# A gated delta-rule layer on one core: the two halves of the triangular merge issued together at each level

## The diff under test

Only the list ORDER is changed; each stage does what it did. `v0 v1`, `m0 m1`, `y0 y1`, `a0 a1`, `xa0 xa1` and so on now stand in pairs, at each of the three levels; `conv4` stands between `v5` and `y4`, and `gram1` behind `solve0`. TensorE's order in the part that changes was

```diff
--- before.py
+++ after.py
@@ -331,17 +331,17 @@
 
 ORDER = """
 tapa1+ conv0+ conv_r0+ tapb1+ am2++ conv3+ core_r3+++ tapc1+ conv2+ scaty++ tapa0+ silu1+ project3+++ tapb0+ gap2+
-conv_r3+ tapc0+ queries0+ silu0+ tapa3+ v0++ tapb3+ yz+ conv_r2+ v1++ tapa2+ dexp0+ y0++ project_r3+++ m0++
-qsq0+ conv5+ gap3+ tapc3+ v2++ dexp1+ tapb2+ keys1+ silu3+ tapc2+ ds0++ y2++ a0++ conv_r5+ xa0++ keys0+ scatx++ loadwo+++ m2++
-m1++ nscal+ gram0+ tapa5+ silu2+ v4++ tapb5+ a2++ y1++ xb0++ ds1++ keys_r1+ tapc5+ y4++ a1++ queries1+ keys_r0+ row2+
-mt0+ factor0++ v3++ m4++ at0+ solve0++ xa1++ ksq0+ tapa4+ conv4+ oz0++ a4++ tapb4+ y3++ qsq1+ st0++ update0++ row3+
-loadw++ o0++ m3++ corev0++ output0++ tapc4+ dl0++ mt1+ gram1+ rhs1++ ksq1+ recall1++ am3++ mt2+ gram2+ conv_r4+ nl0+ v5++
-dexp2+ nl1+ gath+ ds2++ nl2+ gram3+ dexp3+ mt3+ solve1++ a3++ at1+ recallq1++ oz1++ nl3+ dl1++ conv6+ xb1++ m5++
-update1++ st1++ factor1++ row0 at2+ square0++ conv7+ tapa7+ silu4+ y5++ rhs2++ corev1++ recall2++ silu5+ o1++
-output1++ at3+ qs1++ tapb7+ core0++ factor2++ conv_r7+ row1 tapa6+ solve2++ tapc7+ conv_r6+ recallq2++ tapb6+ a5++
-oz2++ gate3+ lane0+ core_r0++ lane1+ update2++ tapc6+ dl2++ output2++ corev2++ lane2+ gathr+ qs2++ vals0+ lane3+
-project0++ st2++ square1++ oz3++ lane4+ recall3++ gate_r3+ o2++ recallq3++ square2++ lane5+ core1++ factor3++ vals_r0+
-silu7+ vals1+ lane6+ silu6+ lane7+ gate0+ corev3++ rhs3++ core_r1++ solve3++ lane8+ qs3++ project1++
+conv_r3+ tapc0+ queries0+ silu0+ tapa3+ v0++ v1++ tapb3+ yz+ conv_r2+ tapa2+ dexp0+ project_r3+++ m0++ m1++ qsq0+
+conv5+ gap3+ tapc3+ dexp1+ tapb2+ keys1+ silu3+ tapc2+ y0++ y1++ ds0++ conv_r5+ silu2+ a0++ a1++ xa0++ xa1++ keys0+
+scatx++ loadwo+++ v2++ v3++ m2++ m3++ gram0+ nscal+ tapa5+ tapb5+ ds1++ y2++ y3++ keys_r1+ a2++ a3++ xb0++ xb1++
+queries1+ keys_r0+ tapc5+ row2+ v4++ v5++ conv4+ mt0+ m4++ m5++ factor0++ y4++ y5++ a4++ a5++ solve0++ gram1+ at0+
+ksq0+ tapa4+ oz0++ tapb4+ qsq1+ st0++ update0++ row3+ loadw++ o0++ corev0++ output0++ tapc4+ dl0++ mt1+ rhs1++ ksq1+
+recall1++ am3++ mt2+ gram2+ conv_r4+ nl0+ dexp2+ nl1+ gath+ ds2++ nl2+ gram3+ dexp3+ mt3+ solve1++ at1+ recallq1++
+oz1++ nl3+ dl1++ conv6+ update1++ st1++ factor1++ row0 at2+ square0++ conv7+ tapa7+ silu4+ rhs2++ corev1++ recall2++
+silu5+ o1++ output1++ at3+ qs1++ tapb7+ core0++ factor2++ conv_r7+ row1 tapa6+ solve2++ tapc7+ conv_r6+ recallq2++
+tapb6+ oz2++ gate3+ lane0+ core_r0++ lane1+ update2++ tapc6+ dl2++ output2++ corev2++ lane2+ gathr+ qs2++ vals0+
+lane3+ project0++ st2++ square1++ oz3++ lane4+ recall3++ gate_r3+ o2++ recallq3++ square2++ lane5+ core1++ factor3++
+vals_r0+ silu7+ vals1+ lane6+ silu6+ lane7+ gate0+ corev3++ rhs3++ core_r1++ solve3++ lane8+ qs3++ project1++
 project_r0++ gap0 output3++ gate_r0+ lane9+ lane10+ putx+ core2++ dl3++ vals_r1+ gate1+ yl+ am0+ lane11+ gate2+
 lane12+ square3++ vals3+ o3++ core_r2++ am1+ project_r1++ project2++ gate_r1+ vals_r3+ puty+ vals2+ scal gate_r2+
 conv1 gap1 vals_r2+ conv_r1 core3++ project_r2++
```

## The computation

```python
def step(St, inp):                       # once per token
    q_t, k_t, v_t, g_t, b_t = inp
    St = St * jnp.exp(g_t)[..., None, None]
    v_old = jnp.einsum('bhk,bhkv->bhv', k_t, St)
    delta = (v_t - v_old) * b_t[..., None]
    St = St + k_t[..., None] * delta[:, :, None, :]
    o = jnp.einsum('bhk,bhkv->bhv', q_t, St)
    return (St, o)
...
mixed = jax.nn.silu(_causal_conv1d(hidden_states @ w_qkv, conv_w))
q, k, v = jnp.split(mixed, [KDIM, 2 * KDIM], axis=-1)
q = _l2norm(q.reshape(Bb, Ss, HK, DK))
k = _l2norm(k.reshape(Bb, Ss, HK, DK))
...
core = core * jax.lax.rsqrt(var + EPS) * norm_weight
core = core * jax.nn.silu(z)
return core.reshape(Bb, Ss, VDIM) @ w_out
```

## The kernel as it stood

| what | value |
|---|---|
| time, median of 3 (lowest to highest) | 1561.65 us (1558.96 to 1563.76) |
| the profiled execution | 1560.53 us, span 1558.7 us |
| busy TensorE, VectorE, ScalarE, GpSimd, whole span | 93%, 70%, 51%, 48% |
| the same, 458 to 516 us (inside the delta stage) | 57.40, 48.53, 40.85, 38.24 of 58 us |
| granted TensorE clock there | 1.00 |
| queries0 of two heads running | start at 480.17 and 542.90 us, 62.7 us apart |
| gram1 (four matmul records on TensorE) | 0.87 us from its start to the next stage's |

### One profiled run, no edit

One profiled execution on the slowest core, in us unless ns is written; L12 is line 12 of the kernel. 1 busy time (PEld: TensorE's weight loads), 2 busy tenths in 40 slices (PEclk: granted clock), 3 DMA queues, 4 the chain that ended last, 5 costly groups with the idle time before them and its releaser, 6 DMA issues. The chain is left out here.

```text
span 1558.7 us, 31096 instructions
## 1 busy us (share of the span) xinstructions
PE 1450.6 (93%) x10256; PEld 1053.1 (68%) x10256; DVE 1098.7 (70%) x2693; ACT 800.4 (51%) x2367; POOL 751.5 (48%) x1035
## 2 busy tenths in 40 slices
PE   3689999999999999999999999987998999988996
PEld 2358777777787777877877778775554545555675
DVE  5579889789898897898988988964544444445345
ACT  1547667758666677576766775743110233331121
POOL 0536675675666756757667567545001012223232
PEclk8889999999999999999999999999999777698999
DMA  1221130112211302122113021110211900001413
GB/s 44 75 67 28 48 74 22 54 41 55 54 28 48 74 22 54 33 62 54 29 47 74 22 54 33 28 20 1 88 31 42 363 1 1 1 1 38 143 52 115
DMA packets 128653, 82.67 MB, mean 53 GB/s; under 512 B 92304, under 2 KB 110992, under 8 KB 128368
## 3 DMA queue, kind: packets, MB, share of 16 engines
q1 hardware_dynamic: 125152, 73.46, 17.2%
q0 software_dynamic: 2256, 6.18, 1.1%
q10 hardware_dynamic: 1088, 1.05, 0.2%
HBM read 62.90 MB, written 17.74 MB: 52 GB/s over the span
## 5 line engine op out<-in xcount | busy, mean ns | idle before, releaser
L903 DVE SCALAR_TENSOR_TENSOR dr_acc<-dr_pp,dr_wh,dr_acc 128x509 f32<-128x509 f32 (+2 forms) x384 | 277.8, 744 | 67.2 <-ACT dr_acc L763 61.3
L1122 PE MATMUL dr_pp<-xnT,dr_wh 128*128 128x512 f32 x512 | 241.2, 605 | 10.7 <-DMA dr_wh<-in_w_head 5.4
L718 POOL TENSOR_TENSOR dr_ds<-dr_dl,dr_hs 128x512 f32<-128x512 f32 x48 | 50.6, 1054 | 228.4 <-ACT dr_dl L866 228.4
L1122 PEld LDWEIGHTS dr_pp<-xnT,dr_wh 128*128 128x128 f32 x512 | 93.8, 193 | 94.3 <-issue 76.1
L763 ACT ACTIVATE dr_acc<-dr_pp,dr_wh 128x512 f32<-128x512 f32 x128 | 86.4, 691 | 105.7 <-PE dr_pp L1122 101.7
L1277 PE MATMUL dr_pp<-dr_wo,xn 128*128 128x256 f32 x512 | 121.3, 380 | 4.1 <-issue 4.1
L1154 PE MATMUL dr_pp<-dr_wh,xnT 128*128 128x256 f32 x512 | 121.6, 387 | 0.0
L1277 PEld LDWEIGHTS dr_pp<-dr_wo,xn 128*128 128x128 f32 x512 | 93.4, 190 | 21.3 <-issue 11.4
L1154 PEld LDWEIGHTS dr_pp<-dr_wh,xnT 128*128 128x128 f32 x512 | 97.5, 195 | 13.6 <-issue 1.0
L1947 POOL TENSOR_SCALAR_AFFINE_SELECT at_pT<-at_pT 128x128 f32<-128x128 f32 x128 | 36.1, 292 | 143.3 <-ACT at_pT L2094 142.3
L730 POOL TENSOR_TENSOR xn<-xn,dr_zs 128x512 f32<-128x512 f32 x64 | 81.6, 1274 | 44.6 <-DVE xn L1097 44.6
(11 more groups left out here) (291 smaller groups left out, 3621.8 us busy)
## 6 DMA issues: line engine op xcount, KB each, us to landing
dr_rows<-gt_rows SPq DMA_DIRECT2D x64, 256.0 KB, 3.8
dr_wh<-in_w_head SPq DMA_DIRECT2D x16, 776.0 KB, 5.9
ex_w<-in_moe SPq DMA_DIRECT2D x18, 608.0 KB, 13.1
dr_wo<-in_w_out SPq DMA_DIRECT2D x16, 256.0 KB, 2.8
dr_sorted_x<-ex_zero SPq DMA_DIRECT2D x1, 3999.0 KB, 29.9
so_xt<-dr_sorted_x SPq DMA_DIRECT2D x3, 1032.0 KB, 10.2
m_w<-in_moe SPq DMA_DIRECT2D x8, 384.0 KB, 3.0
dr_blocks_l<-dr_nl SPq DMA_DIRECT2D x128, 16.0 KB, 1.7
```

What stands on the lines that cost most here:

```text
L903: ins = dve.scalar_tensor_tensor(acc[q][:, back:], flat(ps)[:, 0:S - back], wh[at.ps][:, col:col + 1], acc[q][:, back:], ALU.mult, ALU.add)
L1122: mm = pe.matmul(flat(ps), wh[at.ps][:, w0:w0 + P], k.xnT[:, kt, b * S:(b + 1) * S], start=(kt == 0), stop=(kt == KT - 1))
```

## Measured

Slower: a run takes 14.1% more time than it did.

| | before | after |
|---|---|---|
| time, median of 4 | 1562.7 us | 1775.27 us (1769.63 to 1783.34) |
| ratio to before, 95% interval | | 1.1405 [1.1356, 1.1453] |
| the profiled execution, its span | 1560.53, 1558.7 us | 1783.34, 1781.6 us |
| granted TensorE clock, mean over the span | 0.952 | 0.925 |
| one head, from queries0 to the next queries0 | 480.17 to 542.90: 62.73 us | 492.67 to 568.45: 75.78 us |

The kernel is 14% slower. The two heads of the table differ by 13.05 us. From the first queries0 to the fifteenth, fourteen steps, a head takes 62.40 us on average before (62.33 to 62.84) and 76.75 us after (75.15 to 78.64), 14.35 us more each: 201 of the 223 us between the two profiled executions lie there, in the steady part of the delta stage.

The account below looks back on a forecast made before the run. TensorE, busy in about 99% of the delta stage, was taken as the bound. Waits of 4.7 us less gains of 1.0 gave +3.7 us a head; 3.4 was taken, or 54 us: 1615 us, range 1582 to 1638.

Parts of the forecast that it names:

- merge chain: Delta stage: y4, a4, solve0, dl0, ds0, update0; only gram1 (0.87 us) now stands between solve0 and update0.
- update0 would wait 2.9 us for ds0: TensorE stands ready at about 3.4 us from y4's start, ds0 ends at 6.3: a wait of 2.9 us.
- 0.4 us at solve0: A smaller wait of TensorE at solve0 on the copies a4: 0.4 us a head.
- the waits for X before a second product and for the state at recall2: The wait on X, 0.25 us a head, goes, and a similar one at recall2.
- later waits where rhs1 and the transposes follow closely: Smaller waits of TensorE where rhs1 and the transposes follow closely: about 0.6 us more a head.
- The 0.8 us at v4 and v5: TensorE waits 0.8 us at v4 and v5, as a2 and a3 are eight copies in a row behind y3.
- six groups instead of eight: Merge products run in two fewer groups between full-width products, at 0.3 us a switch: 0.6 us a head gained.

## Looking back

### Why the kernel became 14% slower, and where the prediction fell short

**The direction was right, the size was not.** 1615 us was forecast, in a range of 1582 to 1638; 1775.3 us was measured. The forecast added 3.4 us to each of 16 heads. Measured over fourteen of them, a head takes 76.75 us on average instead of 62.40, 14.35 more.

**The step that failed: the list of TensorE's waits was not complete.** It followed the data of the merge chain alone (copies, transposes, solve, update). It left out the PSUM banks. Four banks go round among convolutions, transposes and grams. The transposes of queries1 take the bank that conv5 filled, and its last tap, tapc5, gives it back. With both halves paired, VectorE does tapc5 only behind eight transposes (xa0 and xa1), two other taps and twelve transposes (xb0 and xb1), a row that it worked off without a recorded wait from 501.90 to 509.72 us; the last twelve alone are 3.8 us. So TensorE stood 5.39 us in each head before queries1. This is the main cause; the forecast had it at nothing. With tapc5 moved ahead of those transposes and the pairs kept, the kernel took 1686.1 us, 89 us of the 213 back. In the kernel before, where nothing is paired, tapc5 moved 3.33 us later gave a wait of 3.33 us and cost 92 us (1651.4 us). Both point at one operation of 0.75 us. Before the change queries1 began 0.05 us behind its end, as in the runs in which it waited for it (0.05 to 0.06), so there was no slack to use up. The same ring gave a second wait that the forecast lacked, 1.45 us at conv5 for tapc3, which now stands behind m0 and m1; with tapc3 alone put first the kernel took 1764.1 us, 11 us less, as half of the wait came back one stage on, at the transposes keys1 (0.71 us).

**The clock was left out too.** While TensorE waits those 5.39 us its granted clock falls from full to 0.50, that is from 2.4 to 1.2 GHz, and in the head at 493 us it was still 0.50 over the next 2.95 us of work. queries1, v4, v5 and conv4 then took 5.06 us from start to start instead of the 3.58 of the kernel with tapc5 moved, and 6.41 in the next head. The page "TensorE: Matmul & The Clock Gate" of the Trainium skill, Part 1, says that the gate passes half or all of the pulses according to how busy the array has been recently; the trace agrees, with 1.00 ahead of the wait and 0.50 at its end.

**What the forecast had right.** It said that update0 would wait 2.9 us for ds0, since ScalarE has the copies a4 and a5 and the sums of squares ksq0 and qsq1 to do before dl0: 2.86 us in the trace. It said 0.4 us at solve0: 0.40. It said that the waits for X before a second product and for the state at recall2 would go: 0.25 and 0.34 us, gone.

**Two smaller terms were off.** About 0.6 us was put down for later waits where rhs1 and the transposes follow closely. The later waits were recall1 0.76, solve1 0.24, solve2 0.45 and a transpose of values 0.42, 1.87 us together; recall1, which waited for st0, is the largest. The 0.8 us at v4 and v5 did not appear: a3 ended at 506.8 us, while TensorE still stood before queries1 (the wait ended at 510.56).

**The gain it took off was about half there.** The forecast credited 0.6 us a head for running the merge products in six groups instead of eight. From each start to the next, less the waits and at full clock, these products took 9.10 us of a head before and 8.78 after (v4 and v5 taken from the run with tapc5 moved ahead): 0.3 us less. In the head as a whole it does not show, since stages ahead of a wait read longer (gram1 1.03 instead of 0.87 us, output0 1.05 instead of 0.89): with tapc5 moved ahead and the clock full, a head less its waits is 62.1 us, against 61.9 in most heads before.

**The sum of one head.** In the head at 493 us the waits are 1.45 + 5.39 + 0.40 + 2.86 + 0.76 + 0.24 + 0.45 + 0.42 = 11.97 us. With 1.5 at the slow clock, and less 0.6 of waits that went, that is 12.9 of its 13.05 us. Over the fourteen heads the waits average 11.8 us against 0.4 before, 11.4 of the 14.35; the other 3.0 are mostly slow clock, which differs from head to head.

**The waits behind the first are not free to remove.** dl0 moved ahead of the sums of squares took the wait at update0 from 2.86 to 0.94 us, and the kernel became slower, 1805.1 us: st0, VectorE's copy of the state that recall1 needs, stands behind two taps that wait for conv_r4, at the end of the same row on ScalarE, so recall1 waited 3.46 us and then ran at half clock. With tapc5, tapc3 and dl0 all moved ahead the kernel took 1693.2 us. With conv_r4 moved ahead of the sums as well, that wait at recall1 went, but the scale factors that GpSimd works out from the sums (nscal) held up VectorE's nl1 by 2.97 us, conv7 waited 1.95 us, and the kernel took 1709.4 us. Pairing leaves a4, a5, twelve sums, dl0 and conv_r4 in one row on ScalarE right behind y5, with only solve0 and gram1 of TensorE's work to cover it. That this row holds the rest of the loss is argued from where the waits fall: every order tried here keeps it, and no run shortened it. Whether some other order of the paired kernel reaches 1560 us stays open: the best of the five orders with pairs kept took 1686.1 us. The places of conv4 and gram1 were not tried alone.

### What to carry to other kernels

When a list sets the order of several in-order engines, go through every wait of each stage on the bottleneck engine, and first the waits for buffers that a ring gives back: the operation that frees the buffer is often not among the data that the change is about. For each, look in the trace at how much earlier than needed it came. A stage that begins 0.05 us behind the release of its buffer, with no wait shown, may have no slack at all; here a release 3.33 us later gave a wait of 3.33 us. Pairing work on the busy engine makes the helper engines' rows longer too, so look at what stands behind those rows, and reckon that a wait taken away may show the next one.

### What the runs showed of the hardware

A wait of a few microseconds on TensorE cost more than itself. After 3.33 us of idleness (the kernel before with tapc5 late) the clock was 0.50 and the next four stages lost 2.6 us; after 5.39 us (the changed kernel) they lost 1.5 in one head and 2.8 in the next, at the same place in the order; after 3.46 us (dl0 alone moved) recall1 took 1.86 us to the next start instead of 0.86 to 0.97. For waits of 2.9 us it went both ways: in the changed kernel update0 ran at full clock behind 2.86 us, from its start 0.97 us to output0, and with tapc5 moved it ran slower behind 2.85 us, 1.35 us to output0, which took 1.70 more, and the clock of 554 to 557 us was 0.59:

```profile
553.98 1.55 PE L1259 MATMUL dr_pA<-dr_ds,dr_ktok 128*128 128x256 f32 x4 [2.85 <-POOL dr_ds L718]
555.33 1.92 PE L1250 MATMUL dr_pB<-dr_dl,dr_dT 128*128 128x128 f32 x8
```

```profile
554.00:557.00 3.00, 3.00 (x12) 2.77 (x13) 2.10 (x3) 2.97 (x4) 2.88 (x2) 0.59 0.00 0
```

So the length of the wait alone did not decide it in these runs. Nor did the clock fall at one point of a wait: of two waits of 5.39 us at queries1 in the changed kernel, it read 0.55 over 507 to 508 us, some 2 us after TensorE stopped at 505.2, and in the next head still 1.00 over 584 to 585 us, 3 to 4 us after it stopped at 580.9.
